# Twenty-two unread TensorE products between the products with W4 and the token transposes of a GNN and FFN stack

## The diff under test

After the last product with W4, TensorE makes 22 products of 128x128 by 128x512 from two slices of `w4_hi`, in turn into the two banks of `pc`. Nobody reads them: the transposes of `tok` write the same banks next. They wait for nothing of their own.

```diff
                 last.then_inc(out4_ps, 1)
 
 
+            for n in range(22):
+                pe.matmul(pc[:, n % NC, :], w4_hi[:, 0, 0:P], w4_hi[:, 1 + n % 2, :], start=True, stop=True)
             for n in range(NC):
                 pe.wait_ge(tok_ready, n + 1)
                 for k in range(DC):
```

## What the kernel has to compute

```python
# _L1_gnn_ref, its end
u = mish(jnp.concatenate([x, agg], axis=-1) @ W3 + b3)
out = u @ W4 + b4
y = x + out
mu = jnp.mean(y, axis=-1, keepdims=True)
var = jnp.mean(jnp.square(y - mu), axis=-1, keepdims=True)
return (y - mu) * jax.lax.rsqrt(var + LN_EPS) * gamma + beta

# _L1_ffn_ref, E = 64 experts of H = 64, K = 2; its x is the layer norm of the stack's x
probs = jax.nn.softmax(x @ Wg + bg, axis=-1)
topk_vals, topk_idx = jax.lax.top_k(probs, K)
sparse_w = jnp.sum(jax.nn.one_hot(topk_idx, E, dtype=probs.dtype) * topk_vals[..., None], axis=-2)
h = jax.nn.relu(jnp.einsum('bsd,edh->bseh', x, W1) + b1)
expert_out = jnp.einsum('bseh,ehd->bsed', h, W2) + b2
out = jnp.einsum('bse,bsed->bsd', sparse_w, expert_out) + x
# and the layer norm of out
```

## Where the time went without the edit

| | us |
|---|---|
| median of 3 runs | 571.71 (570.19 to 573.12) |
| the profiled execution | 569.94 |
| its span in the trace | 567.9 |
| TensorE busy | 511.2 (90% of the span) |
| VectorE busy | 452.7 (80%) |
| ScalarE busy | 375.9 (66%) |

### Its profile

The page is one execution under the profiler, slowest core; times in us unless marked ns, Lnnn a source line. Parts: engine busy times, 40 slices in busy tenths (PEclk is TensorE's granted clock), DMA queues, the critical chain, the costliest instruction groups (busy, mean ns, idle before and its releaser), DMA issues.

```text
span 567.9 us, 7110 instructions
## 1 busy us (share of the span) xinstructions
PE 511.2 (90%) x2545; PEld 421.5 (74%) x2545; DVE 452.7 (80%) x695; ACT 375.9 (66%) x392; POOL 185.1 (33%) x155
## 2 busy tenths in 40 slices
PE   4865598698999999999999999999898579999995
PEld 3643486586888888888888888888787367888884
DVE  7987834479798889889988988988975787776675
ACT  1533435569899899999989999998974614333430
POOL 2327527725425643743664464200000010000001
PEclk9889599899999999999999999999998869999999
DMA  8911026624324333422432342206005924655301
GB/s 233 283 44 37 2 78 197 181 69 143 81 72 146 91 93 111 129 79 90 145 102 82 112 148 59 91 1 237 4 0 190 311 82 142 220 170 172 136 6 39
DMA packets 38510, 65.41 MB, mean 115 GB/s; under 512 B 11156, under 2 KB 19608, under 8 KB 38488
## 3 DMA queue, kind: packets, MB, share of 16 engines
q1 hardware_dynamic: 28888, 33.66, 18.9%
q0 software_dynamic: 9600, 31.46, 18.5%
HBM read 63.54 MB, written 1.57 MB: 115 GB/s over the span
## 4 chain that ended last, share of the span: by engine, by line
PE 77%; DVE 13%; issue 3%; POOL 2%; ACT 2%; DMA 2%; DVEq 0%; SPq 0%
PE pc L904 26%; PE pg L916 9%; PE pg L1087 8%; PE pb L885 5%; PE pb L1063 4%; PE pa L885 4%; PE pa L1063 4%; PE pb L871 2%; POOL edge_rows L445 2%; PE pa L871 2%; DVE oh_s L1166 2%; DVE oh_d L1166 2%; PE pc L755 2%; PE pg L1036 1%; PE pc L989 1%
## 5 line engine op out<-in xcount | busy, mean ns | idle before, releaser
L445 POOL DMA_INDIRECT edge_rows<-xs_rows,idx_rows x60 | 83.6, 1393 | 122.6 <-PE pa L885 94.9
L904 PE MATMUL pc<-w_hi,h_hi 128*128 128x512 f32 x232 | 91.8, 396 | 2.4 <-DVE pre L1348 2.4
L904 PE MATMUL pc<-w_hi,h_lo 128*128 128x512 f32 x232 | 90.4, 389 | 0.0
L904 PE MATMUL pc<-w_lo,h_hi 128*128 128x512 f32 x232 | 90.2, 389 | 0.0
L575 ACT ACTIVATE t<-t 128x1024 f32<-128x1024 f32 x62 | 65.6, 1058 | 13.5 <-DVE t L1308 12.6
L445 POOL DMA_INDIRECT edge_rows<-xd_rows,idx_rows x60 | 66.0, 1101 | 19.4 <-issue 18.0
L464 POOL TENSOR_TENSOR rstd<-var_eps,minus_half 128x1 f32<-128x1 f32 x6 | 4.8, 808 | 199.6 <-DVE var_eps L1493 199.6
L577 ACT ACTIVATE t<-t 128x1024 f32<-128x1024 f32 x62 | 65.8, 1061 | 2.0
L904 PEld LDWEIGHTS pc<-w_hi,h_hi 128*128 128x128 f32 x232 | 43.6, 188 | 11.2 <-issue 2.8
L1348 DVE TENSOR_TENSOR pre<-pc,b_rows 128x512 f32<-128x512 f32 x58 | 37.2, 682 | 16.7 <-PE pc L904 16.7
L904 PEld LDWEIGHTS pc<-w_hi,h_lo 128*128 128x128 f32 x232 | 43.5, 188 | 9.2
(11 more groups left out here) (308 smaller groups left out, 1214.3 us busy)
## 6 DMA issues: line engine op xcount, KB each, us to landing
fw_raw<-in_L_ffn_W_dram SPq DMA_DIRECT2D x16, 1024.0 KB, 7.3
w_sb<-in_L_gnn_W_dram SPq DMA_DIRECT2D x2, 2048.0 KB, 10.1
ea_raw<-in_edge_attr_dram SPq DMA_DIRECT2D x4, 512.0 KB, 7.7
fb_rows<-in_L_ffn_b_dram SPq DMA_DIRECT2D x8, 256.0 KB, 5.9
w_sb<-in_L_gnn_weight_dram SPq DMA_DIRECT2D x1, 1024.0 KB, 8.6
w_raw<-in_L_gnn_W_dram SPq DMA_DIRECT2D x1, 1024.0 KB, 8.0
w_sb<-in_L_gnn_W_dram SPq DMA_DIRECT2D x1, 1024.0 KB, 11.1
edge_rows<-xs_rows,idx_rows POOLq DMA_INDIRECT x60, 4.0
```

The costliest lines, as they stand in the source:

```text
L445: pool.indirect_dma_start(edge_rows[:, s % 2, which, t, :], None, (xs_rows, xd_rows)[which][:, :], bass.IndirectOffsetOnAxis(idx_rows[:, w ...
L904: last = pe.matmul(dest[:, j, :], a[:, parity, k, at], b[:, k, :], start=n == 0, stop=n == 3 * DC - 1)
```

## Forecast, written ahead of the run

The prediction took the kernel, where the change acts, to be bound by the tokens' layer norms on VectorE, then by TensorE. Its sum was 571.7 - 2.3 = 569.4 us, with a range of 568.0 to 571.4.

## Measured

The edit hardly moved the run time (-0.43%).

The changed kernel takes 568.57 us (median of 21 runs, 566.40 to 571.31) against 570.99 us before (median of 21, 569.92 to 573.13). The ratio is 0.9957, with a 95% interval of 0.9943 to 0.9971: 2.4 us faster, clear of the measurement's uncertainty, but by less than half a per cent. The profiled execution took 568.35 us, its span 566.4.

A forecast was written before the change was run, and what follows sets the result against it.

The forecast's parts named there:

- The main cause: Idle gap before the token transposes: granted clock 0.50 from 456.0 to 466.1 us; filler shrinks the idle time to about 0.4 us.
- its figure of 5.46 us: First expert block on TensorE: falls from 6.82 us to about 5.46.
- The filler costs nothing: After the W4 products: the 22 products need 5.0 us, end near 456.8, just ahead of the tokens, and delay nothing.
- The speed-up of TensorE: Transposes, logits and first expert block: TensorE alone gains 3.4 us and ends that block near 466.9.
- The part that is given back: Before the second expert block: gates come at 467.8, TensorE waits 0.9 us, block starts about 468.1 instead of 470.52.
- the lower of its two figures: Gain of 2.1 us if the clock falls again amid the short logits and the first expert block ends near 468.2.
- Then to the end: Behind the second block's start: TensorE is busy without a gap, so 2.4 us should reach the end.
- The other side: Clock falls during the unread products: they take 9.4 us, hold transposes back some 4 us, kernel about 575; slower 0.04.

## Looking back

### Why the prediction was right, and which of its terms were off

The prediction was 569.4 us (568.0 to 571.4), a gain of 0.40% that stays inside half a per cent. Measured were 568.57 us and a gain of 0.43% (0.29 to 0.57), and 0.52% (0.31 to 0.74) in a second set of runs. The forecast time lies 0.8 us too high mostly for its starting point: it counted from 571.7 us, the median of 3 runs, and the median of 21 was 570.99. The gain of 2.3 us it forecast is to be set against 2.4 us by the medians and 2.1 us by the traces.

**The main cause: the clock no longer falls.** Before, TensorE idled 5.3 us while VectorE took the layer norms; the granted clock then was 0.50, which is 1.2 GHz, from 456.0 to 466.1 us. With the 22 products it was 1.00, 2.4 GHz, over the same stretch, and TensorE's path from the first token transpose to the third block of experts shrank from 21.75 to 19.63 us. In the kernel before, the slow stretch was all of the transposes and of the gate logits but only the first 2.6 us of the 6.82 of the first expert block, not most of it, as the prediction says; its figure of 5.46 us for the block at full clock doesn't depend on that. With the same 22 products cut to 16x16 (0.73 us of work instead of 5.15) the clock fell again, and the time was that of the kernel before, ratio 0.9993 (0.9973 to 1.0013). The Trainium skill, page "TensorE: Matmul & The Clock Gate", section "What's actually happening", says that the throttled state is the default and that activity releases it; these two runs agree with that: 22 instructions with 0.73 us of work in all didn't hold the clock, 22 with 5.15 us did.

**The filler costs nothing.** Predicted was that the 22 products take 5.0 us and end just ahead of the tokens. They took 5.15 us and left an idle gap of 0.32 us before the first transpose, and that transpose came 5.30 us after the last W4 product, as against 5.29 before. With 11 products, which left 2.8 us idle, the clock still fell, some 2 to 3 us into the transposes and logits, and slowed the first expert block to 7.34 us; almost nothing was left of the gain (ratio 0.9982, 0.9962 to 1.0003; the second block began 0.11 us sooner, counted from the first transpose). So halving the gap was not enough; numbers between 11 and 22 were not tried.

**The speed-up of TensorE.** Predicted was 3.4 us up to the end of the first expert block, with 0.55 us from the first four transposes, 1.55 to 1.75 from the logits and 1.36 from the first expert block. These terms add up to 3.46 to 3.66, a little more than the 3.4 it went on with. The traces show 0.39 + 1.44 + 1.29 = 3.12 us. Each term was too large, by 0.16, 0.1 to 0.3 and 0.07 us. The four transposes went from 1.14 to 0.76 us and not to half, as the prediction had taken it; why a short burst gains less was not tested. The logits fell from 3.65 to 2.21 us; in their middle the loading of the second chunk's tokens as weights waits 0.16 us for a copy by VectorE, as foretold.

**The part that is given back.** The prediction held that the gates on VectorE stand behind a subtraction (the low parts of expert weights) which moves up only with the transposes, that TensorE would wait 0.9 us for them, and that 2.1 to 2.4 us of the 3.4 would remain. The wait came, 0.83 us, and the two transposes behind it took 0.41 us instead of 0.22, so 2.12 us remained: the lower of its two figures, though the clock did not fall again, which was the case that figure was meant for. That the two agree is chance. The gates came 11.14 us after the first token transpose before, and 10.76 after (468.24 + 0.29 - 457.77): 0.38 us sooner and not 0.55, since the subtraction hung on those same four transposes. That is half of the 0.3 us by which 2.12 falls short of 2.4; the other half is that the second block started 0.47 us after the gates were ready (469.00 - 468.53) and not 0.3.

That VectorE's work capped the gain is shown by moving it. With the transposes of the gates put in the middle of the second block, TensorE no longer waited for the gates, but it waited 0.30 us for the third block's weights, and only 0.4 us was won up to the end of that block (ratio 0.9969, 0.9949 to 0.9989, no better than the change alone). With the third block's weights also made earlier on VectorE, both waits were gone, the path was 18.63 us, and the microsecond was still there at the end of the span (507.6 us from the first token transpose, against 508.6). Without the 22 products the move of the gates left 21.92 us. So the cap was first the gates and right behind them the order of VectorE's work. What stays open is the device time: the ratio of the version with both moves, 0.9936 (0.9912 to 0.9959), doesn't stand clear of 0.9948 (0.9926 to 0.9969) for the plain change beside it.

**Then to the end.** Predicted was that nothing behind takes the gain back, as TensorE is busy without a gap. From the third block to the end it was 88.96 us before and 89.00 after.

**The other side.** The case that the prediction feared, the clock falling while the unread products run and the kernel at 575 us, appears in none of the four profiled executions that had all 22: the products took 5.15 us each time, and the slowest of the 29 timed runs of the change took 571.31 us.

### What to carry to other kernels

Look for a stretch in which a compute-bound engine idles behind a short serial chain and then runs at half clock: the price is paid after the gap, in the work that follows. Here 22 products that nobody reads bought it back; they ended 0.32 us ahead of the data, and their output went to a buffer that is overwritten anyway. Eleven of them, or 22 of 16x16, bought nothing that the time shows. Judge the gain by what the faster engine meets next; here a chain on VectorE of which only 0.4 us moved gave back a third of the 3.1 us. And compare two traces from a common event near the change, since stages elsewhere can differ by a microsecond from run to run.

### What the runs showed that was not expected

- With 11 products the clock fell over 5 us after the last of them, in the midst of the logits, although TensorE had worked again since 459.0 us. In the kernel before it fell about 4.1 us after TensorE's last product, with nothing in between, and with the 16x16 products about 3 us after the last of those (near 456.9 us, by the mean of 0.60 from 456.5 to 458.6). So no single delay holds for these traces.
- The 24 products with W4, ahead of any edit, took 7.35 us (before), 7.35 (tiny products), 7.37 (the change again) 7.35 (both moves), or 8.59 (the change), 8.61 (gates moved, no filler), 8.62 (gates moved, with filler) and 8.63 us (11 products). The difference lies in the clock: in the trace before they started at 444.55, the first microsecond was still fast, and the clock was 0.50 from 445.6 to 448.9 us; in the trace after it was 0.50 from their start. Here too TensorE had idled, for 3.9 us. At full clock 24 products of this form took 5.5 us in the second expert block, so by estimate this stretch, which the change leaves alone, loses 1.9 to 3.1 us. Nobody tried unread products there.
